# Attention with an int8 feed-forward layer: the last tiles' work spread over more engines, three output buffers and five ring places

**Profile.** How to read it: one execution, slowest core, us unless ns; L and a number is a source line. 1 busy time by engine, 2 the same in 40 slices (tenths; PEclk the granted TensorE clock), 3 DMA queues, 4 the chain that set the end, 5 groups by cost and what they waited for, 6 DMA issues and landing times.

```text
span 567.8 us, 15650 instructions; the slowest of 8 cores (557.8 to 567.8 us)
## 1 busy us (share of the span) xinstructions
PE 520.3 (92%) x5746; PEld 244.8 (43%) x5746; DVE 336.1 (59%) x719; ACT 343.2 (60%) x436; POOL 112.9 (20%) x164
## 2 busy tenths in 40 slices
PE   2989999989899999979999999989989899989873
PEld 0546654444344444423434444434444344435542
DVE  0112346574368768634567758753668864766886
ACT  0210045645366576556777877787696998999212
POOL 9400022463432223231310111010000100101000
PEclk9988999999899999989999999999999999999997
DMA  8999866735852037736630131040000410411101
GB/s 111 154 171 158 172 95 96 117 103 134 148 141 77 23 80 188 119 66 116 174 66 22 76 96 40 21 167 30 15 20 13 159 31 12 141 39 23 59 27 76
DMA packets 32055, 50.76 MB, mean 89 GB/s; under 512 B 10988, under 2 KB 13292, under 8 KB 31980
## 3 DMA queue, kind: packets, MB, share of 16 engines
q0 software_dynamic: 14976, 31.46, 31.1%
q1 hardware_dynamic: 17004, 18.29, 10.2%
HBM read 60.92 MB, written 8.52 MB: 122 GB/s over the span
## 4 chain that ended last, share of the span: by engine, by line
PE 66%; DMA 16%; issue 5%; DVE 5%; ACT 4%; POOL 2%; SPq 1%; DVEq 0%; ACTq 0%; POOLq 0%
PE fb L1139 30%; PE ps L1243 12%; PE ob L1274 9%; DMA slot<-xT 7%; PE zb L1318 4%; ACT u L1380 4%; PE ps L1139 4%; DMA wr<-wk 3%; DMA zscr<-rz 3%; PE zb L1274 2%; PE ob L1318 1%; PE ob L1139 1%; DMA out<-x 1%; PE fb L1206 1%; PE zb L1139 1%
## 5 line engine op out<-in xcount | busy, mean ns | idle before, releaser
L1380 ACT ACTIVATE u<-ps 128x1024 f16<-128x1024 f32 (+2 forms) x288 | 265.8, 978 | 122.7 <-PE ps L1243 121.4
L1243 PE MATMUL ps<-qT,kT 64*128 64x256 f16 (+3 forms) x864 | 95.8, 303 | 9.1 <-ACT u L1380 8.8
L1274 PE MATMUL ob<-u,vx 128*64 128x256 f16 (+3 forms) x624 | 82.1, 325 | 6.6 <-ACT osb L1387 6.6
L1139 PE MATMUL fb<-slot,wr 128*64 128x512 f16 x512 | 68.6, 384 | 0.4 <-ACT xqT L1426 0.4
L1479 DVE SCALAR_TENSOR_TENSOR u<-u,cst_sb 128x256 f16<-128x256 f16 (+1 forms) x88 | 54.6, 629 | 24.1 <-ACT u L1380 23.1
L1065 POOL TENSOR_TENSOR osb<-osb,vsum 128x512 f32<-128x512 f32 (+1 forms) x36 | 31.1, 865 | 182.4 <-DVE osb L1490 124.7
L1139 PE MATMUL fb<-wo_sb,slot 128*64 128x512 f16 x464 | 62.8, 384 | 0.0
L1243 PEld LDWEIGHTS ps<-qT,kT 64*128 64x128 f16 x864 | 26.4, 94 | 73.8 <-issue 73.3
L1139 PE MATMUL fb<-wf_sb,xqT 128*64 128x512 f16 x448 | 56.8, 382 | 0.0
L1139 PE MATMUL fb<-wv_sb,slot 128*64 128x512 f16 x416 | 53.4, 390 | 0.0
L1274 PEld LDWEIGHTS ob<-u,vx 128*64 128x64 f16 x624 | 28.3, 109 | 47.8 <-issue 38.2
(11 more groups left out here) (151 smaller groups left out, 601.0 us busy)
## 6 DMA issues: line engine op xcount, KB each, us to landing
x<-x_tok POOLq DMA_DIRECT2D x16, 512.0 KB, 4.5
out<-x SPq DMA_DIRECT2D x16, 512.0 KB, 3.3
rzb<-zscr SPq DMA_DIRECT2D x48, 128.0 KB, 3.2
slot<-xT POOLq DMA_DIRECT2D x16, 256.0 KB, 18.2
wr<-wk POOLq DMA_DIRECT2D x16, 256.0 KB, 5.0
wr<-wq POOLq DMA_DIRECT2D x16, 256.0 KB, 4.5
wk_sb<-wk POOLq DMA_DIRECT2D x8, 256.0 KB, 13.7
wv_sb<-wv POOLq DMA_DIRECT2D x8, 256.0 KB, 31.8
```

The lines of the kernel that those rows point to most:

```text
L1139: m = tensor.matmul(bk[r:r + 64, :], src[:, at + r: at + r + 64], moving, start=start, stop=stop, tile_position=(0, r))
L1243: m = tensor.matmul(pt[:, ab * 512 + col: ab * 512 + col + w], kT[r:r + 64, p * T + kt * 128: p * T + (kt + 1) * 128], qT[r:r + 64, at + q ...
L1274: m = tensor.matmul(bank[r:r + 64, qo:qo + w], vx[:, at:at + 64], u[:, ab * 512 + col: ab * 512 + col + w], start=(i == 0 and j == 0), sto ...
L1380: scalar.activation(dst, src, AF.Square, bias=RSQRT2, scale=RSQRT2).then_inc(s_square, 1)
```

**Old kernel.**

- time before, median of 3 runs: 568.4 us (567.11 to 571.36)
- the profiled execution's own time: 569.42 us
- its span on the slowest core (core 2): 567.8 us
- spans of the eight cores: 557.8 to 567.8 us
- mean granted TensorE clock of core 2: 0.975
- busy: TensorE, VectorE, ScalarE, GpSimd: 520.3, 336.1, 343.2, 112.9 us
- chain of waits: TensorE, DMA, issue, VectorE, ScalarE: 66%, 16%, 5%, 5%, 4%

**Task.**

```python
def layer(x, Wq, Wk, Wv, Wo, weight_q, weight_scale, bias):   # x: (8, 2048, 1024) float32
    # attention, 16 heads of 64: second-order polynomial in place of exp, causal
    s = einsum('bhqd,bhkd->bhqk', q * d ** (-0.5), k)
    attn = where(causal, 1.0 + s + 0.5 * s * s, 0.0)
    z = sum(attn, axis=-1) + 1e-6
    y = einsum('bhqk,bhkd->bhqd', attn, v) / z
    x = layernorm(x + y @ Wo.T)
    # feed-forward with quantised rows
    x_scale = maximum(max(abs(x), axis=-1), 1e-6) / 127.0
    x_q = clip(round(x / x_scale), -128, 127)
    f = (x_q @ weight_q.T) * x_scale * weight_scale + bias
    return layernorm(x + f)
```

**Patch.**

- The last normalisation (pair 39) is done in two halves of 128 columns (`last_norm(0)`, `last_norm(1)`); the output projection of tile 14 waits for the first, that of tile 15 for the second.
- For tiles 14 and 15 the bias pass of VectorE (`x*scale + bias`) becomes a scaling by ScalarE into the room of tile 12 or 13 (`scaled`) and an addition of the bias by GpSimd (`bias_g`).
- The last pass of rows (`(x - mean) * rstd`) of tiles 12 to 15 goes to ScalarE (`final_a`), after a new small VectorE operation (`unroot`); of tile 15 VectorE keeps the first 512 columns.
- Buffers of attention outputs after the first group: three in place of two. Ring places: five in place of seven.

```diff
...
 NB = 6
+NO = 3
 SIGNAL_US = 0.1
...
 NX1 = 4
-WRING = 7
+WRING = 5
 VB = 128
...
             put("scalar", ready, 1.05, 1 if of[0] < NT - 2 else 0, ("integers",) + of, freed)
-            put("vector", ready, 1.3, 2, ("bias",) + of)
+            if of[0] < NT - 2:
+                put("vector", ready, 1.3, 2, ("bias",) + of)
         elif kind == "B":
-            put("vector", max(ready, at[("add", NK - 1)]), 1.5, 0, ("norm_v", NK - 1),
-                lambda t: (freed(t), at.update({("norm", NK - 1): t})))
+            def first(t):
+                at[("last", 0)] = t
+                freed(t)
+
+            put("vector", max(ready, at[("add", NK - 1)]), 1.6, 0, ("last_norm", 0), first)
+            put("vector", max(ready, at[("add", NK - 1)]), 1.2, 0, ("last_norm", 1),
+                lambda t: at.update({("last", 1): t}))
         else:
...
             return there(("xl", t)) and all(there(("norm", g * NP + p)) for p in range(NP - 1 if last else NP))
-        return Job(("A", t, half), NCH, ready, lambda p: [("norm", g * NP + p), ("wo", half, p // 2)], last)
+        return Job(("A", t, half), NCH, ready, lambda p: [("last", t - NT + 2) if g * NP + p == NK - 1 else ("norm", g * NP + p),
+                              ("wo", half, p // 2)], last)
 
...
     main += [load(("x", 3, i), 512, ("A", 3, 0), ("A", 3, 1)) for i in range(4)]
-    tiles_in = [load(("xl", t), 512, ("norm", t + 2) if t < NX1 else ("stored", t - NX1)) for t in range(NT)]
+    tiles_in = [load(("xl", t), 512, ("norm", min(t, NB - NO - 1) + NO) if t < NX1 else ("stored", t - NX1)) for t in range(NT)]
     ring_order = [j.name for ph in by_phase for j in ph if j.name[0] in "KQ" and j.name[1] >= 2]
...
         g = kk // NP
-        b = kk % (NB if g == 0 else 2)
+        b = kk % (NB if g == 0 else NO)
         if which == "a":
...
                           lambda t: put("vector", t, 1.9 if b - a == 2 else 1.4, u, ("scales", a, b),
-                                        lambda t: [quantize(k, t) for k in range(a, b)])))
+                                        lambda t: [scaled(k, t) for k in range(a, b)])))
+
+    def scaled(k, t):
+        quantize(k, t)
+        if k >= NT - 2:
+            put("scalar", max(t, at.get(("stored", k - 2), t + 3.0)), 1.1, 2, ("scaled", k),
+                lambda t: put("gpsimd", t, 2.6, 0, ("bias_g", k), lambda t: at.update({("bias", k): t})))
 
...
         u = 0 if a >= NT - 2 else 2
+        if a >= NT - 4:
+            def finals(t):
+                for k in range(a, b):
+                    if k < NT - 1:
+                        put("scalar", t, 1.1, 1, ("final_a", k),
+                            lambda t, k=k: put("sync", t, 0.6, 2, ("store", k), stored(k)))
+                    else:
+                        put("scalar", t, 0.65, 0, ("final_a", k))
+                        put("vector", t, 0.5, 0, ("final", k, k + 1),
+                            lambda t, k=k: put("sync", t + 0.2, 0.6, 2, ("store", k), stored(k)))
+
+            put("vector", ready, 1.1 if b - a == 2 else 0.85, u, ("moments2", a, b),
+                lambda t: put("scalar", t, 0.35, 0, ("root2", a, b),
+                              lambda t: put("vector", t, 0.5, u, ("unroot", a, b), finals)))
+            return
         put("vector", ready, 1.1 if b - a == 2 else 0.85, u, ("moments2", a, b),
...
     warm["bank"], bank_at[5] = 5, 1e9
-    posts.insert(0, Job(("B",), 1, lambda: there(("spill", NK - 1))))
+    posts.insert(0, Job(("B",), 1, lambda: there(("spill", NK - 1)) and ("add", NK - 1) in at))
     while projections or posts or active:
...
     ub = [sb(f"u{i}", 1024, F16) for i in range(NU)]
-    osb = [sb(f"osb{i}", 512, F32) for i in range(2)] + x1
-    rzb = [sb(f"rzb{i}", 512, F32) for i in range(2)]
-    rzb += [sb(f"rzb{i + 2}", 512, F32, at=place[0] + 2048 * i) for i in range(4)]
+    osb = [sb(f"osb{i}", 512, F32) for i in range(NO)] + x1[:NB - NO]
+    rzb = [sb(f"rzb{i}", 512, F32) for i in range(NO)]
+    rzb += [sb(f"rzb{i + NO}", 512, F32, at=place[0] + 2048 * i) for i in range(NB - NO)]
     xq = [sb(f"xq{i}", D, F16) for i in range(2)]
...
                 t = item[1]
-                lane.wait_ge(s_final, final_of[t])
+                if t >= NT - 4:
+                    lane.wait_ge(s_final_a, nth["final_a", t])
+                if t in final_of:
+                    lane.wait_ge(s_final, final_of[t])
                 sync.dma_start(d_out[t * 128:(t + 1) * 128, :],
...
                 if t < NX1:
-                    norm_wait(lane, t + 2)
+                    norm_wait(lane, min(t, NB - NO - 1) + NO)
                 else:
...
                 add(item[1])
+            elif item[0] == "bias_g":
+                t = item[1]
+                yt = x1[(t - 2) % NX1]
+                lane.wait_ge(s_scaled, nth["scaled", t])
+                lane.wait_ge(s_biasb, 16)
+                gpsimd.tensor_tensor(yt[:, :], yt[:, :], biasb[:, :], ALU.add).then_inc(s_bias_g, 1)
             else:
...
             elif kind == "B":
-                lane.wait_ge(s_norm_v, nth["norm_v", NK - 1])
+                lane.wait_ge(s_last, nth["last_norm", 0])
             elif kind == "T":
...
                 bank_wait(n)
-            norm_wait(lane, o_group(t) * NP + p)
+            if o_group(t) * NP + p == NK - 1:
+                lane.wait_ge(s_last, nth["last_norm", t - NT + 2])
+            else:
+                norm_wait(lane, o_group(t) * NP + p)
             lane.wait_ge(s_wo[half][p // 2], 16)
...
                 scalar.activation(D1(a, b), D1(a, b), AF.Sqrt, bias=c_eps).then_inc(s_root2, 1)
+            elif item[0] == "scaled":
+                t = item[1]
+                lane.wait_ge(s_scales, nth[("scales", o.pair_of[t][0], o.pair_of[t][-1] + 1)])
+                lane.wait_ge(s_store[(t - 2) % NX1], 16 * ((t - 2) // NX1 + 1))
+                scalar.activation(x1[(t - 2) % NX1][:, :], x1[t % NX1][:, :], AF.Copy,
+                                  scale=V1(t, t + 1)).then_inc(s_scaled, 1)
+            elif item[0] == "final_a":
+                t = item[1]
+                xt = x1[t % NX1][:, 512 if t == NT - 1 else 0:]
+                lane.wait_ge(s_unroot, nth[("unroot", o.pair_of[t][0], o.pair_of[t][-1] + 1)])
+                scalar.activation(xt, xt, AF.Identity, bias=MSQ(t, t + 1),
+                                  scale=D1(t, t + 1)).then_inc(s_final_a, 1)
             else:
...
 
-        def last_norm():
-
-            bk = own("B")
+        def last_norm(part):
+
             b, nq = o.buffer[NK - 1][0], width(NK - 1)
-            link(vector.tensor_scalar(rzb[b][:, 0:nq], bk[:, 0:nq], EPS_Z, None, ALU.add))
-            linked()
-            link(vector.reciprocal(rzb[b][:, 0:nq], rzb[b][:, 0:nq]))
-            lane.wait_ge(s_add, nth["add", NK - 1])
-            place_free(lane, NK - 1)
-            linked()
-            vector.tensor_tensor(place_of(NK - 1), osb[b][:, 0:nq], rzb[b][:, 0:nq], ALU.mult).then_inc(s_norm_v, 1)
+            lo, hi = part * 128, (part + 1) * 128
+            if part == 0:
+                bk = own("B")
+                link(vector.tensor_scalar(rzb[b][:, 0:nq], bk[:, 0:nq], EPS_Z, None, ALU.add))
+                linked()
+                place_free(lane, NK - 1)
+                lane.wait_ge(s_add, nth["add", NK - 1])
+            link(vector.reciprocal(rzb[b][:, lo:hi], rzb[b][:, lo:hi]))
+            linked()
+            vector.tensor_tensor(place_of(NK - 1)[:, lo:hi], osb[b][:, lo:hi], rzb[b][:, lo:hi],
+                                 ALU.mult).then_inc(s_last, 1)
 
         def norm(kk):
-            if kk == NK - 1:
-                last_norm()
-                return
             b, nq = o.buffer[kk][0], width(kk)
...
             lane.wait_ge(s_scaled2, nth["resid2", t, half])
-            lane.wait_ge(s_bias, nth["bias", t])
-            vector.scalar_tensor_tensor(xh, bk, 1.0, xh, ALU.mult, ALU.add,
+            if t >= NT - 2:
+                lane.wait_ge(s_bias_g, nth["bias_g", t])
+                yh = x1[(t - 2) % NX1][:, half * 512:(half + 1) * 512]
+            else:
+                lane.wait_ge(s_bias, nth["bias", t])
+                yh = xh
+            vector.scalar_tensor_tensor(xh, bk, 1.0, yh, ALU.mult, ALU.add,
                                         accum_out=(S2b if half else S2a)(t, t + 1)).then_inc(s_resid2, 1)
...
 
+        def unroot(a, b):
+
+            lane.wait_ge(s_root2, nth["root2", a, b])
+            link(vector.reciprocal(D1(a, b), D1(a, b)))
+            linked()
+            vector.scalar_tensor_tensor(MSQ(a, b), M1(a, b), -1.0, D1(a, b), ALU.mult,
+                                        ALU.mult).then_inc(s_unroot, 1)
+
         def final(a, b):
+            if a == NT - 1:
+                vector.tensor_scalar(x1[a % NX1][:, 0:512], x1[a % NX1][:, 0:512], M1(a, b), D1(a, b),
+                                     ALU.subtract, ALU.mult).then_inc(s_final, 1)
+                return
```

(8 more changed lines are left out.)

**Effect.** New time over old: 0.989, so faster.

The kernel after the change takes 562.36 us (median of 4 runs, 560.83 to 563.43) where the kernel before takes 568.98 us beside it: ratio 0.989, 95% interval 0.986 to 0.9921. It is faster by 1.1%. The forecast was 564.4 us. Put beside the kernel before on another chip later, it showed 0.9918 (0.9885 to 0.9951). In some executions the cores of one die run at a lower clock and are several per cent slower; all ratios, and all means over several executions, leave these out.

What follows compares the result with a forecast made beforehand. VectorE's queue on the last four tiles bounds the end; in the middle nearly always busy TensorE can only give back its stops. From 568.4 us, 1.5 us at the end and 2.5 us in the middle give 564.4 us, range 558.5 to 569.5.

Steps and rivals of the forecast that it cites:

- The first term: End of the kernel, VectorE's queue on the last four tiles: a net gain of 1.5 us.
- the second: Middle, TensorE's stops: 3 us gained with a third output buffer, less 0.5 us for ring places, 2.5 us.
- The step on the middle: Near 148.57 us, a third buffer removes TensorE's 1.92 us stop and part of 2.6 us of clock: 3 us.
- The step on the ring places: Middle, loads: five places still run well ahead of use, at a cost of 0.5 us.
- The step on the last normalisation and the last pass of rows: End, first part: splitting the normalisation and giving ScalarE the last pass of tiles 12 and 13 saves 1.1 us.
- The step on the last product: End, second part: without tile 15's bias pass the last product becomes the limit; at most 1.1 us, counted 0.7.

**Why the prediction's total was right and its two parts were not.**

The prediction said 564.4 us from two terms: 1.5 us from the last tiles and 2.5 us from the middle. The kernel took 562.36 us, inside the range, and the direction was right. The first term was not there, and the second was about twice its size; that the total came within about 2 us is partly luck, as the two errors went against each other.

**The main cause of the gain is the third output buffer.** With two buffers and five ring places the kernel took 567.03 us; with a third buffer and nothing else changed, 560.4 us. All of the new work on the last tiles, put alone into the kernel before, left the time where it was (ratio 1.0009, 0.9975 to 1.0043). In the kernel before, TensorE waits 6.6 us on its slowest core for ScalarE to empty attention outputs, which waits for a normalisation on GpSimd, which stands in the queue behind loads that wait for earlier loads. One such chain of that core:

```profile
145.94 0.53 POOL L1043 DMA_DIRECT2D wr<-wq  x1 [1.99 <-DMA wr<-wq]
146.48 1.27 POOL L1073 TENSOR_TENSOR slot<-osb,rzb 128x512 f16<-128x512 f32 x1
147.84 0.59 ACT L1387 COPY osb<-ob 128x512 f32<-128x512 f32 x1 [3.08 <-POOL slot L1073]
```

TensorE went on at 148.57 us, after 1.92 us. After the change the wait of 6.6 us is 0.4 us.

**The step on the middle: right mechanism, size too small.** The prediction took one stop of one core (1.92 us, and part of 2.6 us of clock) and counted 3 us. There were more: in the kernel before another core stopped 5.65 us at the same place, and the core that the prediction had read stopped again for 3.04 us near 247 us and for 1.27 us near 228 us. Idle time and lost clock around the two main places (130 to 160 and 225 to 260 us) add up to 5.8 us per core on average before and 0.8 us after. The worst of them, on two cores of the kernel before:

```profile
150.24 1.06 PE L1274 MATMUL ob<-u,vx 128*64 128x512 f16 x4 [5.65 <-ACT osb L1387]
```
```profile
246.99 0.41 PE L1274 MATMUL ob<-u,vx 128*64 128x512 f16 x2 [3.04 <-ACT osb L1387]
```

The time is that of the slowest core, and the stops differ from core to core: the sum is 1.0 us on one core of the kernel before and 13.7 us on another. As means over the executions, with five ring places, the third buffer took 4.5 us from the average core (560.3 to 555.8) and 6.7 us from the slowest one (565.6 to 558.9).

**The step on the ring places: sign right, size probably too small.** The forecast was 0.5 us lost. Five places in the kernel before made it 0.3% slower (0.05 to 0.59%), about 1.8 us, though the interval reaches down to 0.3 us. The traces point to more than 0.5 us: between 200 and 225 us the sum of idle time and lost clock is 1.0 us per core in the kernel before, 1.7 us in another kernel with seven places, and 3.2 us with five, at a stop of 1.0 to 2.1 us behind VectorE's sums of values. All eight cores have this stop in every kernel with five places, and none has it with seven. With the third buffer as well the sum is 3.1 us, and in the kernel after 3.4 us, so this cost is still there.

**The step on the last normalisation and the last pass of rows: as forecast up to the quantisation's start, then lost.** The forecast was that the split and the pass given to ScalarE save 1.1 us of VectorE. From the product of the last sums to the start of the first quantisation the slowest core of the kernel after needs 535.76 - 519.32 = 16.4 us, that of the kernel before 548.31 - 529.25 = 19.1 us. That is 2.6 us, more than the 1.1 us forecast; but 1.2 us of it is work only put off, as the small operations on tile 15's moments, which stood ahead of the quantisation (547.08 to 548.31 us before), now stand behind it. The quantisation then took 2.18 us in place of 0.81 us, for GpSimd's bias addition of 2.34 us ran beside it. Behind it VectorE stood 1.47 us more on that core for ScalarE's square root of tile 15 (540.62 us), which had stood behind ScalarE's move of tile 14's transposed integers. With that addition made to wait for the quantisation, the stretch from the last sums to the end fell from 39.56 to 37.86 us. Against the kernel before (39.19 us) this is a gain of 1.33 us, close to the 1.5 us forecast for the whole end. So the step that failed is the price of the moved bias: the prediction counted the pass as gone from VectorE and gave nothing for what GpSimd does to VectorE while both work.

The Trainium skill, "SBUF — State Buffer", sections "SBUF: two separate sides" and "Who interferes with whom", says that VectorE and GpSimd share a pair of ports that one of them locks for a whole instruction, and that `tensor_scalar` in its two-port modes and a `tensor_tensor` with both inputs in SBUF are caught by it. The traces agree: the quantisation, a `tensor_scalar`, went from 0.81 to 2.18 us, a `tensor_tensor` on one column from 0.15 to 1.88 us, and each ended within 0.6 us of the end of GpSimd's addition. They do not show a lock up to the addition's very end: the quantisation ended 0.55 us behind it, and alone it takes 0.81 us.

**The step on the last product: the room was filled by another wait.** Without the bias pass of 1.28 us the last product should have become the limit, for 0.7 us. From the first scaling of tile 14 to the last residual sum of tile 15 VectorE took 561.43 - 553.20 = 8.2 us before and 552.65 - 543.81 = 8.8 us after. It now stands 0.83 us for ScalarE's squares of tile 14, and then 0.38 us more for TensorE's product of tile 15. The last product did not come earlier either: it ended 558.82 - 529.25 = 29.6 us after the start of the last sums' product before, and 550.77 - 519.32 = 31.5 us after it in the kernel after. With TensorE's transposition of tile 15 moved forward, so that TensorE had no pause, it ended 552.79 - 523.17 = 29.6 us after it again, the first product of tile 15 stood ready from 551.07 us while VectorE waited the same 0.83 us up to 552.49 us, and the stretch from the last sums to the end stayed at 39.63 us. So an earlier product gains nothing there, and the order in VectorE's queue is what is left to set the end. A kernel with that order mended was not tried.

**What stays open.** The kernel with the transposition moved showed a ratio of 0.9971 (0.9944 to 0.9999) on its chip, although its middle is that of the kernel after, which showed 0.989 and 0.9918 on two others. Up to 510 us its cores lose 33.6 us on average in idle time and clock, against 30.8 and 29.6 us in two profiled executions of the kernel after. The difference is spread from 100 to 450 us, ahead of the tiles that were changed; the pace of the loads on that chip may be the reason, but this is argued and not shown. In the profiled executions the last sums began 7.6 us earlier after the change, but not all of that is the change's. By the same sum 3.6 us of it were lost ahead of 130 us, and 1.4 us were there at the first emptying of outputs (82.05 and 80.69 us). On another chip, where two kernels differed only in the third buffer, that part was 1.1 us, and the first emptying began at 79.1 us with two buffers and at 78.7 us with three.

**What to carry to other kernels.**

Price a stop on every core and at every place where the same group shows it; the group's total wait on the page (6.6 us here) is a better start than one line of a timeline, and where the slowest of eight cores counts, a buffer that takes up the spread in load times is worth more than its average. Before work is moved from VectorE to GpSimd, list what VectorE does in those microseconds (here 1.4 us were lost on one instruction). A pass taken from a queue gives time only if what stands next in it is ready: look for the wait that will take its place.

**What the runs showed of the hardware.**

The same pause of TensorE had two outcomes. On core 2 of the kernel before it stood 2.69 us for the quantisation and the granted clock stayed at 1.00; on core 0 of the same execution, after a pause as long, it fell to its lower level of 1.2 GHz:

```profile
544.00:545.00 1.00, 0.00 (x0) 1.00 0.00 0
545.00:546.00 1.00, 0.47 (x10) 0.73 0.00 0
546.00:547.00 1.00, 1.00 (x16) 0.50 0.00 0
```

The stretch from the last sums to the end was 39.3 to 39.4 us on core 0 and the five others whose clock fell, and 38.5 us on core 2 and core 4, so the fall cost 0.9 us there. A pause of 2.7 us at this place ended in a lower clock on 20 of 24 cores, in the profiled executions of three kernels; one of 3.8 to 3.9 us, in four executions with the stretched quantisation, on all 32; one of 2.5 us, with the addition behind the quantisation, on 3 of 8, and these three were not slower to the end than the five others (37.8 to 38.0 us). So a fall did not have its price everywhere.

A GpSimd addition of 2.34 us can stretch a VectorE instruction on a single column to 1.88 us; the small instructions of one input around it kept their 0.21 us.
